# Stage 2 of a graph layer: one reciprocal per token and head, and q split after two copies by DMA

## The edit

The denominators of a pair are now summed token by token: for each tile and group of four heads one matmul with q·gram as the weights and four 0/1 columns gives a value per token and head (125 x 16 in all). N is added and the reciprocal taken on these 16 columns; they are repeated over 32 columns, transposed back by four TensorE transposes and copied out by ScalarE into `rdf`. The block matmul, its high and low operands and the two reciprocals of 128 x 250 are gone.

q is transposed once (`turn_q`) instead of twice. From the transposed q, four DMAs write two copies of it into `q_dup`, partitions 0 to 63 and 64 to 127; ScalarE rounds both halves to fp32r, and VectorE replaces the lower half (partitions 64 to 127) by the remainder. The rows of the selection matrix are reordered to fit. q_st is loaded by DMA rather than by VectorE. The output bias is added on VectorE instead of GpSimd. The orders of work of all engines change. The two waits on `s_qst` before `load_first` (3 MB of expert weights and biases) stand where one stood; both the new DMAs and those loads go out from SyncE.

```diff
                 for part in range(2):
                     for x in {i, (i + d) % HD}:
-                        s[hp * 64 + part * HD + x, (hp * CH + ch) * 128 + f] = 1
+                        s[part * 64 + hp * HD + x, (hp * CH + ch) * 128 + f] = 1
...
         q_st = sb("q_st", [PT, 2, 2 * D])
-        q_hl = sb("q_hl", [PT, 2, 2 * H, 2, HD], F32R)
+        q_dup = sb("q_dup", [128, H // 2, NP])
         q_hlT = sb("q_hlT", [128, 2, H // 2, NP], F32R)
...
         w_t = sb("w_t", [128, G, NP])
-        w_hi, w_lo = sb("w_hi_b", [128, G, NP], F32R), sb("w_lo_b", [128, G, NP], F32R)
-        blk_r = sb("blk_r", [128, 128], F32R)
+        den = sb("den_b", [PT, 2, H])
+        rden = sb("rden", [PT, 2, H])
+        rdx = sb("rdx", [PT, 2, H, HD])
+        rdf = sb("rdf", [128, G, NP])
         y_t = sb("y_t", [128, G, NP])
...
                 def step(j, r, div):
+                    p = r % 2
                     if isinstance(j, int) and j == TILES // 2 - 2:
-                        sp.wait_ge(s_qst, TILES // 2)
+                        sp.wait_ge(s_qst[0], 16 * (TILES // 2 - TILES // 4))
+                        sp.wait_ge(s_qst[1], 16 * (TILES // 4))
                         load_first(sp)
-                    sp.wait_ge(s_x2, j)
-                    sp.dma_start(out_v[:, bass.ds(j * 2 - 2, 2), :], row[:, (r - 1) % 4, :, 0:D]
-                                 ).then_inc(s_out[(r - 1) % 4], 16)
-                run(sp, 1, TILES // 2 + 1, step)
...
+                    if inside(j + 2, TILES // 2):
+                        wait(sp, s_trf, j + 1)
+                        sp.dma_start(q_st[:, p, :].rearrange("p (t d) -> p t d", t=2),
+                                     q_all[:, bass.ds(j * 2 + 4, 2), :]).then_inc(s_qst[p], 16)
+                    if inside(j + 1, TILES // 2):
+                        sp.wait_ge(s_evf, j + 2)
+                        wait(sp, s_qlo, j + 1)
+                        for part in range(2):
+                            for b in range(2):
+                                sp.dma_start(q_dup[64 * part:64 * part + 64, bass.ds(b, G, 2), :],
+                                             q_fT[64 * b:64 * b + 64, 1 - p, :, :]).then_inc(s_qd, 16)
+                    if inside(j - 1, TILES // 2):
+                        sp.wait_ge(s_x2, j)
+                        sp.dma_start(out_v[:, bass.ds(j * 2 - 2, 2), :], row[:, (r - 1) % 4, :, 0:D]
+                                     ).then_inc(s_out[(r - 1) % 4], 16)
+                run(sp, -2, TILES // 2 + 1, step)
...
                     p = r % 2
-                    if inside(j, TILES // 2):
-                        if isinstance(j, int) and j == 0:
-                            pool.wait_ge(b_ld, LOADS)
-                        xj = x_all[:, bass.ds(j * 2, 2), :]
-                        pool.tensor_tensor(xj, xj, bproj_t[:].unsqueeze(1).to_broadcast([PT, 2, D]),
-                                           ALU.add).then_inc(s_xb, 1)
...
                         wait(pool, s_tmp, j)
                         pool.tensor_tensor(prod[:], rows[:, p, :, 0:D].rearrange("p t (h d) -> p t h d", h=GH),
                                            gp[:].unsqueeze(3).to_broadcast([PT, 2, GH, GD]), ALU.mult).then_inc(s_prod, 1)
-                        pool.wait_ge(s_wh, j + 1)
-                        wait(pool, s_yn[1], j)
-                        pool.tensor_tensor(w_lo[:], w_t[:], w_hi[:].bitcast(F32), ALU.subtract).then_inc(s_wl, 1)
...
+                        if nxt and k == 1:
+                            act.wait_ge(s_trf, j + 2)
+                            wait(act, s_fin1, j)
+                            wait(act, s_w2, 2 * j)
+                            act.activation(q_fT[:, 1 - p, :, :].rearrange("p g n -> p (g n)"), p_tr[:, 0:2 * NP],
+                                           ACT.Copy).then_inc(s_evf, 1)
+                        if k == 4 and inside(j - 3, TILES // 2):
+                            if isinstance(j, int) and j == 3:
+                                act.wait_ge(s_qst[0], 32)
+                            act.wait_ge(s_trx, j - 2)
+                            act.activation(x_T.rearrange("p k n -> p (k n)"), p_tr[:, 0:2 * NP],
+                                           ACT.Copy).then_inc(s_evx, 1)
                         if main and k == 5:
                             act.wait_ge(s_gs, j + 1)
                             wait(act, s_gp, j)
                             act.activation(ge[:], gs[:], ACT.Exp).then_inc(s_ge, 1)
...
-                        if main and k == 9:
-                            act.wait_ge(s_w2, 2 * (j + 1))
-                            wait(act, s_wl, j)
-                            wait(act, s_yn[1], j)
-                            act.activation(w_hi[:], w_t[:], ACT.Copy).then_inc(s_wh, 1)
...
-                        if nxt and k == 12:
-                            act.wait_ge(s_trf, j + 2)
-                            wait(act, s_w2, 2 * j)
-                            act.activation(q_fT[:, 1 - p, :, :].rearrange("p g n -> p (g n)"), p_tr[:, 0:2 * NP],
-                                           ACT.Copy).then_inc(s_evf, 1)
+                        if nxt and k in (12, 13):
+                            act.wait_ge(s_qd, 64 * (j + 2))
+                            wait(act, s_fill, j * FILLS)
+                            b = 2 * (k - 12)
+                            act.activation(q_hlT[:, 1 - p, b:b + 2, :].rearrange("p b n -> p (b n)"),
+                                           q_dup[:, b:b + 2, :].rearrange("p b n -> p (b n)"), ACT.Copy
+                                           ).then_inc(s_qhi, 1)
...
-                                           ACT.Copy).then_inc(s_evx, 1)
+                        if main and k == 14:
+                            act.wait_ge(s_rdt, j + 1)
+                            wait(act, s_y[1], j)
+                            act.activation(rdf[:].rearrange("p g n -> p (g n)"), p_tr[:, 0:2 * NP],
+                                           ACT.Copy).then_inc(s_evr, 1)
+                        if k == 16 and inside(j - 4, TILES // 2):
...
+                            pe.wait_ge(b_ini, 6)
                             pe.wait_ge(b_ld, LOADS)
-                        pe.wait_ge(s_evh, 2 * (j + 1))
+                        pe.wait_ge(s_qlo, j + 1)
...
                         q = slice(HD * r, HD * r + HD)
-                        pe.matmul(p_y[g][q, 0:NP], coef[:, g, c, q], sq[:, g, r, c, :], start=c == 0,
-                                  stop=False, skip_group_check=True)
+                        mm = pe.matmul(p_y[g][q, 0:NP], coef[:, g, c, q], sq[:, g, r, c, :], start=c == 0,
+                                       stop=g == 1 and c == CH - 1, skip_group_check=True)
+                    if g == 1 and c == CH - 1:
+                        mm.then_inc(s_yn[1], 1)
 
                 def finish(g, j, p):
 
...
                               skip_group_check=True)
                     pe.matmul(p_y[g][:, 0:NP], lin[:, g, :], q_fT[:, p, g, :], start=False, stop=True,
-                              skip_group_check=True)
-
-                def spread_norm(g, j, p):
-
-                    pe.wait_ge(s_wl, j + 1)
-                    for i, w in enumerate((w_hi, w_lo)):
-                        mm = pe.matmul(p_y[g][:, NP:2 * NP], blk_r[:], w[:, g, :], start=i == 0, stop=i == 1,
-                                       skip_group_check=True)
-                    mm.then_inc(s_yn[g], 1)
-
-                def turn_hl(j, p, i):
-
-                    pe.wait_ge(s_qhi, j + 1)
-                    pe.wait_ge(s_qlo, j + 1)
-                    if i == 0:
-                        wait(pe, s_evx, j - 3)
-                    else:
-                        pe.wait_ge(s_evh, 2 * j + 1)
-                    for b in range(2):
+                              skip_group_check=True).then_inc(s_fin1 if g else s_yn[0], 1)
+
+                def sum_denominators(j):
+
+                    pe.wait_ge(s_w2, 2 * (j + 1))
+                    for u in range(2):
+                        for g in range(G):
+                            mm = pe.matmul(p_gram[0:PT, u * H + R * g:u * H + R * g + R],
+                                           w_t[:, g, u * PT:(u + 1) * PT], cst[:, C_M4:C_M4 + R], start=True, stop=True)
+                    mm.then_inc(s_dsum, 1)
+
+                def spread_reciprocals(j):
+
+                    pe.wait_ge(s_rdx, j + 1)
+                    wait(pe, s_gev, j - 2)
+                    pe.wait_ge(s_evf, min(j + 2, TILES // 2) if isinstance(j, int) else j + 2)
+                    for g in range(G):
                         for u in range(2):
-                            hh = 2 * (2 * i + b)
-                            mm = pe.transpose(
-                                p_tr[:, b * NP + u * PT:b * NP + (u + 1) * PT],
-                                q_hl[:, p, u * H + hh:u * H + hh + 2, :, :].rearrange("p h w d -> p (h w d)").bitcast(F32),
```

(181 more changed lines are left out.)

93 lines of the change are left out of this document (29 added, 64 removed).

## What the kernel has to compute

```python
def _L0_mix_ref(x, Wqkv, bqkv, Wproj, bproj, temperature):   # H = 8 heads of D = 32
    qkv = (x @ Wqkv.T + bqkv).reshape(B, N, 3, H, D)
    q, k, v = ...
    q = q * scale                                            # scale = D ** 0.25
    v1 = jnp.concatenate([jnp.ones((B, H, N, 1)), v], axis=-1)
    qn = _normalize(q) * (scale * temperature)
    kn = _normalize(k) * scale
    vN = v1 / N
    kv_mod = jnp.einsum('bhni,bhnj,bhne->bhije', kn, kn, vN)
    kv = jnp.einsum('bhnd,bhne->bhde', kn, vN)
    vsum = jnp.sum(vN, axis=-2)[:, :, None, :]
    y = (0.5 * jnp.einsum('bhni,bhnj,bhije->bhne', qn, qn, kv_mod)
         + scale ** 2 * jnp.einsum('bhnd,bhde->bhne', qn, kv) + scale ** 4 * vsum)
    y_norm, y = y[..., :1], y[..., 1:]
    out = jnp.transpose(y / y_norm, (0, 2, 1, 3)).reshape(B, N, H * D)
    return out @ Wproj.T + bproj

xn = _layernorm(x)
x = x + _L0_gnn_ref(xn, edge_index, ...) + _L0_mix_ref(xn[None], ...)[0]
x = x + _L0_ffn_ref(_layernorm(x)[None], ...)[0]             # 8 experts, top 1, capacity 977
```

## The kernel as it stood

| What | Number |
|---|---|
| median of three runs | 1279.06 us |
| the profiled execution: its own time, and its span | 1281.49 us, 1279.7 us |
| busy over the span: TensorE, VectorE, ScalarE, GpSimd | 89%, 78%, 60%, 49% |
| busy between 480 and 720 us (240 us): TensorE, VectorE | 216.2 us, 202.7 us |
| busy in the same stretch: ScalarE, GpSimd | 146.2 us, 167.5 us |
| granted TensorE clock in eight windows of 30 us in that stretch | 0.89 to 1.00 of full speed |
| DMA busy share in those windows, mean over 16 engines | 0.15 to 0.17 |
| VectorE, ns of one: copy to q_st L1047, remainder of q L1104 | 431, 895 |
| VectorE, ns of one: add of the constant N L1023, last step of y L1028 | 415, 478 |
| TensorE busy us in the stretch: transposes of q_hl L910, block matmuls L895, transposes of q_st L952 | 14.2, 13.5, 8.5 |
| DMA between 780 and 810 us, where the expert weights are loaded | 111 GB/s |
| GpSimd, ns of one: remainder w_lo L743, bias add L725 | 1274, 1279 |
| ScalarE, ns of one: q_hl L807, w_hi L822, transposed q L812 | 640, 621, 610 |

### Its profile

One profiled execution on the slowest core, in us unless ns is written; L12 is line 12 of the kernel. 1 busy time (PEld: TensorE's weight loads), 2 busy tenths in 40 slices (PEclk: granted clock), 3 DMA queues, 4 the chain that ended last, 5 costly groups with the idle time before them and its releaser, 6 DMA issues. The chain is left out here.

```text
span 1279.7 us, 28454 instructions
## 1 busy us (share of the span) xinstructions
PE 1144.2 (89%) x9301; PEld 841.5 (66%) x9301; DVE 995.8 (78%) x1962; ACT 767.0 (60%) x1758; POOL 628.0 (49%) x606
## 2 busy tenths in 40 slices
PE   4999999999859998988899898863999999999993
PEld 2544444444437776766677676652999998998993
DVE  2999999999957987888888897763577777777663
ACT  3666666666437775655656665522666666666762
POOL 1465555555547666766767766541013232232133
PEclk8999999999969999999999998975999999999997
DMA  3222222221131111111111111312114223232200
GB/s 105 71 68 65 66 66 66 66 66 56 30 53 33 35 42 43 41 45 36 42 41 42 40 44 42 123 37 92 51 65 111 67 79 109 59 102 93 66 15 15
DMA packets 69563, 76.52 MB, mean 60 GB/s; under 512 B 29500, under 2 KB 58397, under 8 KB 69377
## 3 DMA queue, kind: packets, MB, share of 16 engines
q1 hardware_dynamic: 42116, 55.99, 14.8%
q0 software_dynamic: 26688, 18.77, 6.3%
q10 hardware_dynamic: 696, 0.95, 0.2%
HBM read 42.31 MB, written 35.90 MB: 61 GB/s over the span
## 5 line engine op out<-in xcount | busy, mean ns | idle before, releaser
L790 ACT ACTIVATE sq<-p_sel 128x500 f32<-128x500 f32 (+1 forms) x425 | 226.9, 578 | 95.7 <-PE p_sel L869 93.3
L1263 POOL DMA_INDIRECT out<-res,token x64 | 98.6, 1541 | 306.9 <-DVE res L1436 292.3
L239 DVE TENSOR_TENSOR feat<-kv 125x2048 f32<-125x2048 f32 x100 | 232.8, 2329 | 3.5 <-ACT kv L333 2.9
L869 PE MATMUL p_sel<-q_hlT,sel 128*128 128x250 f32 x800 | 178.7, 327 | 12.8 <-ACT sq L790 12.7
L1381 DVE TENSOR_TENSOR h_lo<-h,h_hi 128x492 fp32r<-128x492 f32 x128 | 84.9, 667 | 99.3 <-ACT h_hi L1289 98.8
L869 PEld LDWEIGHTS p_sel<-q_hlT,sel 128*128 128x128 f32 x800 | 124.8, 195 | 55.1 <-ACT sq L790 34.6
L1360 PE MATMUL p_o<-w_hi,h_hi 128*123 128x256 f32 x512 | 146.2, 286 | 1.1 <-DVE h_lo L1381 1.1
L1360 PE MATMUL p_o<-w_hi,h_lo 128*123 128x256 f32 x512 | 143.8, 281 | 0.0
L1360 PE MATMUL p_o<-w_lo,h_hi 128*123 128x256 f32 x512 | 143.7, 281 | 0.0
L1285 ACT ACTIVATE h<-p_h,b_now 128x492 f32<-128x492 f32 x128 | 85.1, 665 | 76.5 <-PE p_h L1337 66.7
L422 PE MATMUL p_acc<-feat,kv 125*32 125x512 f32 x800 | 109.6, 620 | 14.3 <-DVE feat L239 14.3
(11 more groups left out here) (191 smaller groups left out, 2684.7 us busy)
## 6 DMA issues: line engine op xcount, KB each, us to landing
q_all<-in_w SPq DMA_DIRECT2D x16, 1024.0 KB, 15.0
slots<-blank SPq DMA_DIRECT2D x24, 334.4 KB
slot_rows<-slots SPq DMA_DIRECT2D x16, 501.6 KB
table<-t_st SPq DMA_DIRECT2D x50, 127.0 KB
x_all<-in_x SPq DMA_DIRECT2D x50, 125.0 KB
out<-row SPq DMA_DIRECT2D x25, 250.0 KB
out<-res,token POOLq DMA_INDIRECT x64, 5.2
q_all<-in_b SPq DMA_DIRECT2D x1, 984.0 KB
```

Of the source, the lines that this page charges most:

```text
L239: return eng.tensor_tensor(feat[:, u, R * g:R * g + R, 0:NF].rearrange("p h (d i) -> p h d i", d=ND), view(k, 0, [[KVW, R], [0, ND], [1, H ...
L790: act.activation(o, p_sel[k % 3][:, 0:n], ACT.Square).then_inc(s_sqd, 1)
L869: mm = pe.matmul(bank[:, c * NP:(c + 1) * NP], sel[:, (head % 2) * CH + ch, :], q_hlT[:, p, head // 2, :], start=True, stop=True)
L1263: pool.indirect_dma_start(out, bass.IndirectOffsetOnAxis(ap=token[:, (2 * p + b - 2) % 4, i:i + 1], axis=0), res[:, b, i, :], None, bounds ...
```

## Expected

VectorE was taken to bound stage 2, then TensorE at 15.8 us plus 0.9 of stalls: 2.3 us over 21 intervals, 48 us, less 7 at the last pair, net gain 41. Predicted 1238 us, 1222 to 1260 in 8 of 10 cases.

## On the chip

New time over old: 1.0278, so slower.

The changed kernel took 1315.9 us (median of four runs, 1314.04 to 1319.73), the kernel before beside it 1280.13 us. The ratio is 1.0278, with a 95% interval of 1.0245 to 1.0312: 2.8% slower, where 3% faster was forecast. The profiled execution has a span of 1312.2 us, 32.5 us more than before.

A forecast was written before the change was run, and what follows sets the result against it.

The forecast's parts named there:

- the 48 us expected against them: Middle of stage 2: each of 21 intervals between pairs shortens by 2.3 us, 48 us in all.
- VectorE sheds 2.9 us a pair and falls to about 13 us; TensorE becomes the floor and a pair takes 16.7 us: Stage 2 pairs: VectorE loses 5.6 us, gains 2.7; TensorE's floor of 15.8 us plus 0.9 of stalls gives 16.7.
- VectorE, and the order in which it serves the others, set the pace: Stage 2 before the change: VectorE, 84% busy, and its serving order set the 19.0 us interval, with TensorE idle for it.
- the 2.3 forecast: Stage 2: saving per interval between pairs, from 19.0 to 16.7 us, over 21 intervals.
- GpSimd sheds 2.6 us: Stage 2, per pair: GpSimd's work falls by 2.6 us.
- the 0.7 reckoned: Stage 2, per pair: the bias add costs VectorE 0.7 us, part of the 2.7 us it gains.
- The copies of q are hidden but for the last pair, 7 us: Stage 2: q's copies have about 10 us and stay hidden; the last pair's queue behind 3 MB of weights, costing 7 us.
- The strongest way to the other side: Stage 2: q's chain doesn't fit one period, TensorE waits about 3 us per first fill; end near 1300 us; slower: chance 0.09.
- The rival's lower clock: In that slower case, TensorE waits about 3 us at each pair's first fill at a lower granted clock.

## Looking back

### Why the prediction was wrong

**The main cause.** The change took VectorE's work off the pairs but left standing a loop that the prediction didn't see, and lengthened it. With four buffers for the rows, VectorE's row sum in a step waits until the scatter that GpSimd issues in the same step has landed; that scatter stands behind GpSimd's gathers, and these behind the statistics of the previous row sum. One turn took 18.75 us before and 19.52 us after the change, by the traces of a turn around 605 us. In 7 of 18 turns the changed kernel took 20.1 us instead: TensorE, which now stops before each pair's first fill, went on at 0.62 to 0.66 of its full clock, and VectorE's slot numbers, which the scatter needs too, came late. With six buffers instead of four and the rest of the change untouched, the kernel took 1267.8 us instead of 1315.9 and most intervals fell to 16.8 us. On top of this, sending q through SyncE's DMA queue made the stage start 13.6 us later and its last three intervals 9.3 us longer. These two ends are the larger part of the 32.5 us by which the span grew; the loop is why the 48 us expected against them never came.

Point by point:

- *VectorE sheds 2.9 us a pair and falls to about 13 us; TensorE becomes the floor and a pair takes 16.7 us.* VectorE's work was sized rightly. With the loop cut by six buffers it was busy 75% of a 16.8 us interval, 12.6 us, and TensorE 99%. That the interval came so near to 16.7 us is in part luck: the sum had 15.8 us of TensorE's work and 0.9 us of stalls, and measured were 16.6 us of work and 0.2 us of stalls. The 15.8 us were those of the first pairs, without the routing of earlier pairs. A reciprocal of 125 x 16 took 0.25 us where two of 128 x 250 took 3.4.
- *VectorE, and the order in which it serves the others, set the pace, so less work there shortens the pair.* This step failed. Between 480 and 720 us VectorE was busy 84% and GpSimd 70%, but the pace was a loop across engines and a DMA, in which each was idle in turn. The trace of before held it: before the row sum VectorE waited 0.5 to 0.8 us for "DMA slots<-row,slot" in 7 of the 18 middle pairs, and statistics, rstd, gathers, adds, scatters and landing add up to the 18.75 us of a turn without a gap. With six buffers and nothing else, even the old kernel fell from 1282.3 to 1270.2 us in runs on the same chip, 18.6 us a pair. So with the loop cut in both kernels the change saves 1.5 us a pair, against the 2.3 forecast. With the loop in place, less work on VectorE alone could gain little: the mean interval of 19.2 us stood only 0.4 us above the turn.
- *GpSimd sheds 2.6 us.* Only half of it was in the loop: the bias add, 1.26 us. The remainder w_lo stood in a part of its list where it waited anyway. And the new order of VectorE gave 1.52 us back: GpSimd's eps add on 2 columns took 1.20 us instead of 0.19 because it ran beside VectorE's new remainder of 64 x 1000 (1.20 us), and its gathers now start 0.48 us later, behind the sum over heads. 0.45 us more went to the landing of the scatter in that turn, 0.1 us on average. With the bias add alone back on GpSimd the kernel took 1355.5 us, about 40 us more than the changed kernel: GpSimd's items are on the path, though it is busy only 44% of the span. The bias add wasn't cheap on VectorE either: 1.30 us on average between 500 and 740 us instead of the 0.7 reckoned, since it often ran beside GpSimd's add. In the turn at 605 us it took 2.5 us and still ended before VectorE's wait for the scatter, so it cost nothing there.
- *The copies of q are hidden but for the last pair, 7 us.* Between the pairs they were hidden: TensorE's waits for q all but vanished with six buffers. At the end the loss was 9.3 us; with the expert weights issued behind the last copies 6.9 us of it came back. So that term was right in kind and near in size.
- *The start was left out.* The first pair has nothing to hide behind: load by DMA, transpose, evacuation, copy by DMA, rounding and remainder took 21.0 us from the stage's first DMA to the first fill, where it had been 7.3. The first row sum came 13.6 us later. With the constants moved behind the copies the first fill came only 1.2 us nearer to the first DMA, and with q's load ahead of everything not at all, since the copies then took longer. The shortest time that each part took in the changed kernel and these two still gives 17.8 us in sum, as an estimate, so most of it is latency of the longer chain and perhaps 3 us the queue.
- *The strongest way to the other side* named TensorE waiting about 3 us at each pair's first fill, for the chain of q, at a lower granted clock, and an end near 1300 us. The wait came, 26.6 us in 240 us, about 2.2 us a pair, and the lower clock in 8 of 18 turns. But the chain wasn't their cause: ScalarE had the rounded q ready, and VectorE came late to the remainder because it had waited about 5 us for the scatter.
- *The rival's lower clock was priced only through TensorE's own time.* It acted through a second loop beside the first: row sum, remainder of q, first fill and Gram matmuls on TensorE, VectorE's routing, slot numbers, scatter. At 0.64 of full speed the Gram matmuls took 1.63 us instead of 1.01. In the 7 turns in which the slot numbers ended last, a pair took 1.0 us more than in ten of the other eleven, which went at full clock but for one. With the sum over heads ahead of the row sum and the remainder of q behind three small operations, GpSimd's part got 1.6 us shorter, yet the kernel took 1346.5 us: the slot numbers came 2.9 us later on average and ended last in every turn.

That VectorE's remainder and GpSimd's eps add exclude each other is read from their common end, 608.5 us. The Trainium skill, page "SBUF — State Buffer", section "Who interferes with whom", states that a VectorE instruction with two SBUF inputs contends with a GpSimd instruction that reads SBUF, and calls the ports that they share an exclusive lock. The trace agrees, in both directions: 1.20 us for 2 columns on GpSimd, and, with the bias add back there, 3.33 us instead of 0.16 on VectorE's slot numbers beside GpSimd's two adds.

What stays open: why the granted clock fell behind some of TensorE's stops and not behind others. A stop of 2.55 us was followed by 0.64 of full speed and one of 2.65 us by 1.00. That the lower clock made the slot numbers late is read from the traces; no run changed the clock alone. The landing of the scatter differed by 0.45 us between the two turns compared, and by 0.1 us on average; its cause wasn't tried. Nor was the six-buffer kernel tried with a mended start and end.

### What to carry to other kernels

Before work is taken off the busiest engine, follow one turn of the steady state from an instruction back to itself, across engines and DMA landings, and add it up: if that sum is the period, only what lies on it counts, whatever the busy shares say. Do it for several turns, since two loops of nearly the same length can take turns as the longer one. A wait of half a microsecond for a buffer's release, seen in 7 of 18 turns, was the visible edge of such a loop here, and more buffers test it with a small edit. When data is moved to a DMA in a pipelined stage, cost the first and the last turn apart from the middle, since there the latency has nothing to hide behind and the queue may hold bulk loads.

### What the runs showed of the hardware

- Elementwise instructions of VectorE and GpSimd held each other up for whole instructions, also where the one that waited was small: on GpSimd 2 columns took 1.20 us instead of 0.19 beside VectorE's 1000 columns, and on VectorE 2 columns took 3.33 us instead of 0.16, up to the end of two adds of 1.28 us on GpSimd.
- A reciprocal on VectorE took 1.72 us for 128 x 250 and 0.25 us for 125 x 16: it pays to take it before a value is repeated over columns.
- TensorE's granted clock was 0.93 and 0.96 of full speed (2.4 GHz) over the two stretches in which it was busy 89% and 90% of the time, with a stop of about 2.2 us before each pair's first fill. Behind the first fill it was 0.62 to 0.68 in 8 of 18 turns and 1.00 in ten. In the six-buffer kernel, which had hardly any such stops, it was 1.00.
- 512 KB copied within SBUF by four DMAs were usable 6.6 us after the first of them was issued in the changed kernel's first pair, 8.1 us with 0.4 MB of constants right behind them, 10.6 us with selections and constants ahead, and some 25 us with 3 MB of expert weights ahead.
